# The end of a mixture-of-experts stage: who adds the last two arrays of expert sums, and on which queues they are loaded

## The chip, the cores and the metric

The kernel runs on one core of a Trainium2 chip. The metric is the device time of one execution in microseconds (us). The core's engines are called PE (matrix multiplications), DVE (vector engine), ACT (scalar engine), Pool and SP; each works through its own list of instructions in order, and they meet only at semaphores. SP, ACT and Pool also issue DMA transfers, each on a queue of its own.

## The reference

The program is a two-layer decoder on `x` of shape (8, 112, 512): self-attention, cross-attention and a mixture of experts in layer 0, then self-attention, cross-attention and a dense feed-forward in layer 1, each added to `x` behind a layer norm. Only the end of layer 0 matters here:

```python
def _L0_ffn_ref(hidden_states, ...):
    ...
    g = jnp.einsum('th,ehi->tei', t, Wg)
    u = jnp.einsum('th,ehi->tei', t, Wu)
    act = jax.nn.silu(g) * u
    moe = jnp.einsum('tei,te,eih->th', act, wfull, Wd)
    shared = jax.nn.silu(t @ Wsg) * (t @ Wsu) @ Wsd
    return resid + (moe + shared).reshape(B, S, H)
```

There are 32 experts, each token takes 8 of them, and there is one shared expert for all tokens. Its result goes into `x + ...`, and the next layer begins with `_layernorm(x)`.

## The kernel before, in words

The tensor `x` lies in SBUF as `[112, 8, 512]` floats: 112 positions on partitions, 8 batches, 512 features. `moe` (line 1553) gathers the tokens of each expert into 72 blocks (`NBLK`) of 128 rows, two experts' halves to a block. For each block PE forms gate and up (lines 2100, 2102) and the down projection (2129, 2131), DVE copies the result out of PSUM into `yb` (2029), and Pool scatters the rows with an adding DMA into arrays of sums in DRAM (`scatter`, lines 1730 to 1737). There are four such arrays: two pairs, an even and an odd one, each with one array for the upper and one for the lower half of a block. The odd pair is complete ten blocks before the end and is loaded and added early (`load_odd`, 1829, and `add_odd`, 2038, counted in `odd_done`). The even pair, `sums_dram[0]` and `sums_dram[1]`, is complete only when the last scatter has landed; its landings are counted in `summed[0]` and `summed[1]`.

The shared expert's batches 0 to 4 are worked before the blocks, batches 5 to 7 behind them. `prod_shared` (1864) and `add_shared` (1872) are DVE's part of it: the second adds a batch of PSUM to `x`.

The end of the stage, which the change touches, is this:

- `load_even` (1675) waits for one array's last scatter and issues four DMAs, one for each pair of batches, 448 KB each. SP calls it for `sums_dram[0]` into `y`, with the four semaphores `early_in` (1718). ACT calls it for `sums_dram[1]` into `x2`, which the profile names `f_x`, with the four semaphores `late_in` (1857); that call stands between two small pieces of ACT's work for the shared expert. The profile lists all eight DMAs at line 1678.
- DVE adds. `add_first(b)` (2055) waits for `early_in[b // 2]` and adds `y` to `x`. `add_last(b)` (2060) waits for `late_in[b // 2]` and adds `x2` to `x`, then waits for itself and forms the statistics of the next layer norm (`bn_stats`, 2065).
- DVE's order is written out by hand (lines 2067 to 2081): `add_first` for batches 0 to 5, `add_shared(6)`, `add_last` for 0 to 3, `add_shared(7)`, `add_first` for 6 and 7, `add_last` for 4 to 7.
- Pool has nothing to do behind its last scatter (1758).

All engines then meet at a barrier (line 91, at the end of the stage's semaphores), and the next stage starts with `b_norm`: DVE aggregates the statistics (160), Pool forms the reciprocal root (191), DVE normalises (172), PE transposes (218) and then multiplies (225 to 227).

Of the kernel before, what the change touches and what calls it, by code (L numbers as in the profile page):

```python
# [13 lines left out]
ALU = mybir.AluOpType  # L14
# [4 lines left out]
B, S, D = 8, 112, 512  # L19
# [16 lines left out]
NBLK = (NHALF + 1) // 2  # L36
# [1516 lines left out]
def moe(nc, g, name, x, x_back, x2, w, wr_dram, bias, consts_dram, w_dram, rows_dram, sums_dram):  # L1553


    with ExitStack() as ctx:
        def sb(n, shape, dt=F32):
            return ctx.enter_context(nc.sbuf_tensor(f"{name}_{n}", shape, dt))
# [18 lines left out]
        y = sb("y", [S, B, D])  # L1577
# [68 lines left out]
        early_in = [sem(f"early_in{h}") for h in range(B // 2)]  # L1646
        late_in = [sem(f"late_in{h}") for h in range(B // 2)]
        rows_in = [sem(f"rows_in{i}") for i in range(NR)]
        summed = [sem(f"summed{i}") for i in range(4)]
# [17 lines left out]
        def sums_of(n):  # L1667

            return n % 2 if n < NBLK - TAIL else 0

        def pairs_in(at, n):

            return sum(sums_of(m) == at for m in range(n))

        def load_even(e, i, into, arrived):
            e.wait_ge(summed[i], 16 * pairs_in(0, NBLK))
            for h in range(B // 2):
                e.dma_start(into[:, 2 * h:2 * h + 2, :],
                            sums_dram[i][2 * h * S:2 * (h + 1) * S, :].rearrange("(b s) d -> s b d", b=2)
                            ).then_inc(arrived[h], 16)  # L1680

        def unit_of(b):

            return b if b < FRONT else NBLK + b
# [5 lines left out]
        @block.sync  # L1690
        def _(sp):
            sp.dma_start(wr[:, :, :], wr_dram).then_inc(wr_in, 16)
            sp.dma_start(mc[:, :], consts_dram).then_inc(consts_in, 16)
            sp.dma_start(shared[:, :], w_dram[E_MOE]).then_inc(shared_in, 16)
            sp.wait_ge(zero_set, 1)
            sp.dma_start(rows_dram[T:TROWS, :], zero).then_inc(tail_set, 16)
            for i in range(4):
                sp.dma_start(sums_dram[i].rearrange("(a p) d -> p a d", p=P),
                             zero[:, 0:D].unsqueeze(1).broadcast_to([P, TROWS // P, D])).then_inc(sums_set, 16)
            for b in range(B):  # L1700
                sp.wait_ge(y_done, b + 1)
                sp.dma_start(rows_dram[b * S:(b + 1) * S, 0:D], y[:, b, :]).then_inc(rows_set, 16)
            sp.wait_ge(step, STEP_SHARE)
            sp.dma_start(rows_dram[0:T, D:HR].rearrange("(b s) e -> s b e", b=B), score[:, :, :]).then_inc(share_set, 16)
            sp.wait_ge(tabs_done, 4)
            for r in range(E_MOE):
                if r >= RING:
                    last = sp.value_load(ends[0:1, r - RING:r - RING + 1], min_val=0, max_val=NBLK)
                expert = sp.value_load(order[0:1, r:r + 1], min_val=0, max_val=E_MOE - 1)
                at = sp.value_load(slots_at[0:1, r:r + 1], min_val=0, max_val=RING * EW)  # L1710
                if r:
                    sp.wait_ge(ring_in, 16 * r)
                if r >= RING:
                    sp.wait_ge(dn_done, last + FRONT)
                sp.dma_start(ring[:, bass.ds(at, EW)], w_dram[bass.ds(expert, 1)].squeeze(0)).then_inc(ring_in, 16)
            sp.wait_ge(ring_in, 16 * E_MOE)
            sp.wait_ge(odd_done, B)
            load_even(sp, 0, y, [early_in[h] for h in range(B // 2)])

        @block.gpsimd  # L1720
        def _(pool):
            def gather(n):
                if n >= NR:
                    pool.wait_ge(prod_done, FRONT + n - NR + 1)
                    pool.wait_ge(bt_done, n - NR + 1)
                pool.indirect_dma_start(rows[n % NR][:, :], None, rows_dram[:, :],  # L1726
                                        bass.IndirectOffsetOnAxis(ap=idx[:, n:n + 1], axis=0)
                                        ).then_inc(rows_in[n % NR], 16)

            def scatter(n):  # L1730
                pool.wait_ge(yb_done, n + 1)
                at = sums_of(n)
                for i, places in ((2 * at, idx[0:HP, n:n + 1]), (2 * at + 1, upper_idx[:, n:n + 1])):
                    if pairs_in(at, n):
                        pool.wait_ge(summed[i], 16 * pairs_in(at, n))
                    pool.indirect_dma_start(sums_dram[i][:, :], bass.IndirectOffsetOnAxis(ap=places, axis=0),  # L1736
                                            yb[halves[i % 2], n % 2, :], None, compute_op=ALU.add).then_inc(summed[i], 16)

            pool.memset(zero, 0.0).then_inc(zero_set, 1)
            pool.wait_ge(ms_done, 1)  # L1740
            pool.tensor_tensor(rrms[:, :], ms[:, :], g.const("power")[0:S, :], ALU.pow).then_inc(rrms_done, 1)
            pool.wait_ge(y_done, B)
            pool.wait_ge(x_back, 16)
            for b in range(B):
                pool.tensor_tensor(x[:, b, :], x[:, b, :], x2[:, b, :], ALU.add).then_inc(x_done, 1)
            pool.wait_ge(idx_done, 3)
            pool.wait_ge(rows_set, 16 * B)
            pool.wait_ge(tail_set, 16)
            pool.wait_ge(share_set, 16)
            pool.wait_ge(sums_set, 64)  # L1750
            for n in range(3):
                gather(n)
            for n in range(NBLK):
                if n + 3 < NBLK:
                    gather(n + 3)
                if n:
                    scatter(n - 1)
            scatter(NBLK - 1)

        @block.scalar  # L1760
        def _(act):
# [5 lines left out]
            def collect_a(u):  # L1767
                act.wait_ge(at_done, u + 1)
                if u >= 2:
                    act.wait_ge(dn_done, u - 1)  # L1770
                act.activation(aT[:, u % 2, :, 0:S], ps_a[:, u % 2 * EI:(u % 2 + 1) * EI]
                               .rearrange("p (c s) -> p c s", c=NC)[:, :, 0:S], ACT.Copy).then_inc(aT_done, 1)
# [81 lines left out]
            collect_a(unit_of(FRONT))  # L1854
            silu_of(unit_of(FRONT + 1))
            act.wait_ge(odd_done, B)
            load_even(act, 1, x2, late_in)
            collect_a(unit_of(FRONT + 1))
            silu_of(unit_of(FRONT + 2))
            collect_a(unit_of(FRONT + 2))  # L1860
# [2 lines left out]
        def _(dve):  # L1863
            def prod_shared(b):
                u = unit_of(b)
                dve.wait_ge(silu_done, u + 1)
                if u >= 2:
                    dve.wait_ge(at_done, u - 1)
                dve.tensor_tensor(prod[0:S, u % 2, :], ps_gu[u % 2][0:S, EI:2 * EI], silu[0:S, u % 2, :],
                                  ALU.mult).then_inc(prod_done, 1)  # L1870
# [167 lines left out]
            def add_odd(b):  # L2038
                dve.wait_ge(odd_in, 32)
                dve.wait_ge(x_done, B)  # L2040
                if b < FRONT:
                    dve.wait_ge(add_done, b + 1)
                dve.tensor_tensor(x[:, b, :], x[:, b, :], y[:, b, :], ALU.add).then_inc(odd_first, 1)
                dve.wait_ge(odd_first, b + 1)
                dve.tensor_tensor(x[:, b, :], x[:, b, :], x2[:, b, :], ALU.add).then_inc(odd_done, 1)

            for n in range(NBLK):
# [4 lines left out]
                if n >= NBLK - 3:  # L2052
                    for b in range(3 * (n - NBLK + 3), min(3 * (n - NBLK + 3) + 3, B)):
                        add_odd(b)
            def add_first(b):
                dve.wait_ge(add_done, b + 1)
                dve.wait_ge(early_in[b // 2], 16)
                dve.tensor_tensor(x[:, b, :], x[:, b, :], y[:, b, :], ALU.add).then_inc(first_sum, 1)

            def add_last(b):  # L2060
                dve.wait_ge(late_in[b // 2], 16)
                dve.wait_ge(first_sum, b + 1)
                dve.tensor_tensor(x[:, b, :], x[:, b, :], x2[:, b, :], ALU.add).then_inc(total_sum, 1)
                dve.wait_ge(total_sum, b + 1)
                dve.bn_stats(g.stats[:, b, :], x[:, b, :])

# [2 lines left out]
            prod_shared(6)  # L2069
            add_shared(5)  # L2070
            prod_shared(7)
            for b in range(6):
                add_first(b)
            add_shared(6)
            for b in range(4):
                add_last(b)
            add_shared(7)
            add_first(6)
            add_first(7)
            for b in range(4, B):  # L2080
                add_last(b)

        @block.tensor
        def _(pe):
# [743 lines left out]
```

## Time and profile before

| what | value |
|---|---|
| three runs | 2422.39, 2433.91, 2434.66 us; median 2433.91 us |
| the profiled execution's own time | 2430.01 us |
| its span, first to last instruction | 2428.2 us |
| mean granted clock of TensorE in it | 0.956 of full speed |
| busy in the span | PE 2208.1 us (91%), DVE 1312.2 (54%), Pool 984.8 (41%), ACT 925.1 (38%) |
| instructions on Pool, on DVE | 787, 2358 |
| bytes moved by DMA | 194.38 MB |

The profile gives times from the start of the span. A row of a timeline has the start in us, the duration in us, the engine, the line of the kernel, the operation, the output and the inputs by name, their shapes, and how many instructions were merged; in square brackets stands the idle time of the engine before it and what ended that. For several merged instructions the duration runs from the first start to the last end. A queue named q1 carries what SP issues, q10 what ACT issues.

### The profile page before, as it was taken

The numbers are of one execution on the slowest core, as the hardware profiler recorded it, in microseconds if no ns is written. First come the engines' busy times: TensorE is split into PE (matmuls) and PEld (weight loads), VectorE is DVE, ScalarE is ACT, GpSimd is POOL, SyncE is SP. The second block draws the span as 40 slices with busy tenths as digits, with TensorE's granted clock in tenths as the row PEclk, the third lists the DMA queues.
The fourth block names the chain that finished last, engine by engine and source line by source line (L and its number), as shares of the span: only waits on it lengthen the run. The fifth ranks groups of instructions, "written<-read, shape, count | busy, mean of one in ns | idle before, by whom it ended". The sixth has DMA issues, their size and how long they took to land. (4 is left out here: it accounts for less than half of the span.)

```text
span 2428.2 us, 41046 instructions
## 1 busy us (share of the span) xinstructions
PE 2208.1 (91%) x15152; PEld 1588.1 (65%) x15152; DVE 1312.2 (54%) x2358; ACT 925.1 (38%) x1630; POOL 984.8 (41%) x787
## 2 busy tenths in 40 slices
PE   7889999697999999889999998697879999979997
PEld 6658777476888887643333333286657777759997
DVE  4554666557777777553333332686762666643333
ACT  1332222244445444236666665114533332322221
POOL 2333554356655564315666665253433110012220
PEclk9989999799999999989999999899999999979999
DMA  3002010121111110376666879620021000011110
GB/s 124 24 26 84 27 40 1 66 74 57 61 45 65 53 57 9 118 266 158 141 147 140 241 197 279 158 81 25 2 83 43 26 14 27 1 52 53 52 52 31
DMA packets 56909, 194.38 MB, mean 80 GB/s; under 512 B 8260, under 2 KB 8516, under 8 KB 49860
## 3 DMA queue, kind: packets, MB, share of 16 engines
q1 hardware_dynamic: 36660, 147.44, 17.9%
q0 software_dynamic: 17280, 38.94, 8.2%
q10 hardware_dynamic: 2784, 5.51, 0.8%
q8 instruction: 119, 1.95, 0.3%
q14 instruction: 66, 0.54, 0.1%
HBM read 158.70 MB, written 33.16 MB: 79 GB/s over the span
## 5 line engine op out<-in xcount | busy, mean ns | idle before, releaser
L2100 PE MATMUL bank<-m_ring,m_bT 128*64 x576 | 266.6, 606 | 3.5 <-DMA m_ring<-in_m_w 3.4
L2102 PE MATMUL bank<-m_upper,m_bT 128*64 128x512 f32 x576 | 266.6, 607 | 0.0
L2018 DVE SCALAR_TENSOR_TENSOR m_prod<-bank,m_slot_rows,m_silu 64x256 f32<-64x256 f32 x144 | 69.6, 483 | 274.0 <-ACT m_silu L1765 271.4
L2100 PEld LDWEIGHTS bank<-m_ring,m_bT 128*64 128x64 f32 x576 | 73.9, 138 | 142.4 <-issue 142.4
L1736 POOL DMA_INDIRECT m_sum<-m_yb,m_idx x72 | 102.8, 1428 | 143.0 <-DVE m_yb L2029 110.1
L1820 ACT ACTIVATE m_upper<-m_ring 128x1024 f32 x144 | 143.4, 1046 | 2.5 <-issue 2.4
L856 ACT ACTIVATE y_att_p_rows<-bank,y_att_n_top 112x375 f32<-112x375 f32 x128 | 71.6, 572 | 190.1 <-DVE y_att_n_top L898 190.1
L2129 PE MATMUL bank<-m_ring,m_aT 128*64 x288 | 135.4, 592 | 0.7 <-DVE m_aT L2035 0.7
L2131 PE MATMUL bank<-m_upper,m_aT 128*64 128x512 f32 x288 | 135.4, 593 | 0.0
L225 PE MATMUL bank<-f_hT_hi,f_w_hi 128*128 128x448 f32 x288 | 111.3, 387 | 10.9 <-DVE f_q L1391 3.1
L853 ACT ACTIVATE x_att_pT<-x_att_s_clip 125x336 f32<-125x336 f32 x128 | 55.3, 485 | 159.8 <-DVE x_att_s_clip L892 159.8
L1283 POOL TENSOR_TENSOR f_att_turned<-f_att_turned,consts 128x448 f32<-128x448 f32 x64 | 74.4, 1162 | 102.0 <-ACT f_att_turned L1333 102.0
L1826 ACT ACTIVATE m_upper<-m_ring 128x1024 f32 x72 | 76.1, 1057 | 99.6 <-PE bank L2131 99.6
L2317 POOL TENSOR_TENSOR z_w_lo<-z_raw,z_w_hi 128x1024 fp32r<-128x1024 f32 x21 | 50.3, 2394 | 149.4 <-ACT z_w_hi L2343 149.4
L1736 POOL DMA_INDIRECT m_sum<-m_yb,m_upper_idx x72 | 101.1, 1404 | 22.0 <-issue 19.8
L227 PE MATMUL bank<-f_hT_hi,f_w_lo 128*128 128x448 f32 x288 | 108.0, 375 | 0.0
L226 PE MATMUL bank<-f_hT_lo,f_w_hi 128*128 128x448 f32 x288 | 107.9, 375 | 0.0
L225 PE MATMUL bank<-f_att_wo_hi,f_att_oT_hi 128*112 128x512 f32 x256 | 104.2, 407 | 1.1 <-DVE f_att_oT_lo L1441 0.9
L1726 POOL DMA_INDIRECT m_slot_rows<-m_rows,m_idx x72 | 72.5, 1008 | 73.9 <-DVE m_upper_idx L1971 38.9
L226 PE MATMUL bank<-f_att_wo_lo,f_att_oT_hi 128*112 128x512 f32 x256 | 102.0, 398 | 0.0
L227 PE MATMUL bank<-f_att_wo_hi,f_att_oT_lo 128*112 128x512 f32 x256 | 101.5, 397 | 0.0
L225 PE MATMUL bank<-z_hT_hi,z_w_hi 128*128 128x448 f32 x256 | 95.1, 371 | 6.4 <-POOL z_w_lo L120 6.4
(498 smaller groups left out, 6197.4 us busy)
## 6 DMA issues: line engine op xcount, KB each, us to landing
m_ring<-in_m_w SPq DMA_DIRECT2D x32, 1536.0 KB, 7.9
f_raw<-in_f_wq SPq DMA_DIRECT2D x64, 256.0 KB, 2.6
z_raw<-in_z_w SPq DMA_DIRECT2D x7, 1536.0 KB, 6.3
f_att_wo_raw<-in_f_wo SPq DMA_DIRECT2D x16, 512.0 KB, 3.7
m_sum<-m_slot_rows SPq DMA_DIRECT2D x4, 2048.0 KB, 18.3
x_c_raw<-in_ctxT SPq DMA_DIRECT2D x8, 752.0 KB, 4.7
y_c_raw<-in_ctxT SPq DMA_DIRECT2D x8, 752.0 KB, 4.3
a_raw<-in_a_wqk SPq DMA_DIRECT2D x8, 256.0 KB, 4.1
```

Source lines behind the costliest of these rows:

```text
L225: pe.matmul(out, w_hi, x_hi, start=first, stop=False)
L226: pe.matmul(out, w_hi, x_lo, start=False, stop=False)
L227: return pe.matmul(out, w_lo, x_hi, start=False, stop=last)
L1283: pool.tensor_tensor(tokens(turned[:, i % 2, :]), tokens(turned[:, i % 2, :]), table(rope[1]), ALU.mult).then_inc(sin_done, 1)
L1726: pool.indirect_dma_start(rows[n % NR][:, :], None, rows_dram[:, :], bass.IndirectOffsetOnAxis(ap=idx[:, n:n + 1], axis=0)).then_inc(rows_ ...
L1736: pool.indirect_dma_start(sums_dram[i][:, :], bass.IndirectOffsetOnAxis(ap=places, axis=0), yb[halves[i % 2], n % 2, :], None, compute_op= ...
L1820: act.activation(upper[:, n % 2, i * KC * EI:(i + 1) * KC * EI], ring[:, bass.ds(slot + i * KC * EI, KC * EI)], ACT.Copy).then_inc(upper_d ...
L1826: act.activation(upper[:, n % 2, 2 * KC * EI:EW], ring[:, bass.ds(slot + 2 * KC * EI, NC * D)], ACT.Copy).then_inc(upper_done, 1)
L2100: pe.matmul(ps_gu[u % 2][0:HP, :], bT[:, n % 2, k, 0:HP], ring[:, bass.ds(slot + at, D)], start=(k == 0), stop=(k == KC - 1))
L2102: o = pe.matmul(ps_gu[u % 2][HP:P, :], bT[:, n % 2, k, HP:P], upper[:, n % 2, at:at + D], start=(k == 0), stop=(k == KC - 1))
L2129: pe.matmul(ps_d[u % 2][0:HP, :], aT[:, u % 2, c, 0:HP], ring[:, bass.ds(slot + at, D)], start=(c == 0), stop=(c == NC - 1))
L2131: o = pe.matmul(ps_d[u % 2][HP:P, :], aT[:, u % 2, c, HP:P], upper[:, n % 2, at:at + D], start=(c == 0), stop=(c == NC - 1))
```

## The change

SP now loads both arrays of sums for batch pairs 0 and 1 on its queue, and ACT both arrays for pairs 2 and 3 on its own. On each queue the two arrays alternate, pair by pair, and each DMA has its own array's wait ahead of it. Pool gets eight additions behind its last scatter: for each batch, in order, it waits for that batch's pair in both arrays and adds `x2` to `y`. DVE loses `add_first` and `add_last`; `add_even(b)` adds Pool's total to `x` and forms the statistics. DVE's order becomes `add_even` for batches 0 to 3, `add_shared(6)`, `add_shared(7)`, `add_even` for 4 to 7.

```diff
-        def load_even(e, i, into, arrived):
-            e.wait_ge(summed[i], 16 * pairs_in(0, NBLK))
-            for h in range(B // 2):
-                e.dma_start(into[:, 2 * h:2 * h + 2, :],
-                            sums_dram[i][2 * h * S:2 * (h + 1) * S, :].rearrange("(b s) d -> s b d", b=2)
-                            ).then_inc(arrived[h], 16)
+        def load_even(e, pairs):
+            for h in pairs:
+                for i, (into, arrived) in enumerate(((y, early_in), (x2, late_in))):
+                    e.wait_ge(summed[i], 16 * pairs_in(0, NBLK))
+                    e.dma_start(into[:, 2 * h:2 * h + 2, :],
+                                sums_dram[i][2 * h * S:2 * (h + 1) * S, :].rearrange("(b s) d -> s b d", b=2)
+                                ).then_inc(arrived[h], 16)
...
             sp.wait_ge(odd_done, B)
-            load_even(sp, 0, y, [early_in[h] for h in range(B // 2)])
+            load_even(sp, (0, 1))
...
             scatter(NBLK - 1)
+            for b in range(B):
+                pool.wait_ge(early_in[b // 2], 16)
+                pool.wait_ge(late_in[b // 2], 16)
+                pool.tensor_tensor(y[:, b, :], y[:, b, :], x2[:, b, :], ALU.add).then_inc(first_sum, 1)
...
             act.wait_ge(odd_done, B)
-            load_even(act, 1, x2, late_in)
+            load_even(act, (2, 3))
...
-            def add_first(b):
+            def add_even(b):
                 dve.wait_ge(add_done, b + 1)
-                dve.wait_ge(early_in[b // 2], 16)
-                dve.tensor_tensor(x[:, b, :], x[:, b, :], y[:, b, :], ALU.add).then_inc(first_sum, 1)
-
-            def add_last(b):
-                dve.wait_ge(late_in[b // 2], 16)
                 dve.wait_ge(first_sum, b + 1)
-                dve.tensor_tensor(x[:, b, :], x[:, b, :], x2[:, b, :], ALU.add).then_inc(total_sum, 1)
+                dve.tensor_tensor(x[:, b, :], x[:, b, :], y[:, b, :], ALU.add).then_inc(total_sum, 1)
                 dve.wait_ge(total_sum, b + 1)
                 dve.bn_stats(g.stats[:, b, :], x[:, b, :])
...
-            for b in range(6):
-                add_first(b)
+            for b in range(4):
+                add_even(b)
             add_shared(6)
-            for b in range(4):
-                add_last(b)
             add_shared(7)
-            add_first(6)
-            add_first(7)
             for b in range(4, B):
-                add_last(b)
+                add_even(b)
```

## Rows read from the trace of the kernel before

**Rows 1.** Waits from 1541 to 1580 us: who waited for whom, total, times, longest.
```profile
POOL b_norm_rstd L191 <- DVE b_norm_var L162: 27.3, 1, 27.3
...
PE bank L218 <- DVE b_norm_h L172: 19.2, 1, 19.2
```

**Rows 2.** Busy time by stretch: length, PE, PEld, DVE, ACT, Pool, clock, DMA share, GB/s.
```profile
1560.00:1575.60 15.60, 0.00 (x0) 0.00 (x0) 13.14 (x21) 0.00 (x0) 0.00 (x0) 0.57 0.36 88
```

**Rows 3.** Timeline of DVE from 1555 us to the barrier.
```profile
1555.63 2.49 DVE L2058 TENSOR_TENSOR x<-x,m_y 112x512 f32<-112x512 f32 x4
...
1561.99 0.69 DVE L2063 TENSOR_TENSOR x<-x,f_x 112x512 f32<-112x512 f32 x1 [1.02 <-DMA f_x<-m_sum]
...
1563.33 0.68 DVE L2063 TENSOR_TENSOR x<-x,f_x 112x512 f32<-112x512 f32 x1
...
1567.28 0.67 DVE L1878 TENSOR_TENSOR x<-bank,x 112x512 f32<-112x512 f32 x1
1567.87 1.28 DVE L2058 TENSOR_TENSOR x<-x,m_y 112x512 f32<-112x512 f32 x2
...
1573.75 0.69 DVE L2065 BATCH_NORM_STATS2 stats<-x 112x6 f32<-112x512 f32 x1
1575.63 0.64 DVE L160 BATCH_NORM_AGGREGATE b_norm_mv<-stats 112x2 f32<-112x6 f32 x8 [1.19 <-PEq L91]
```

**Rows 4.** Line 1678, loads of SP, then of ACT: durations, starts, issue to landing.
```profile
L1678 SPq DMA_DIRECT2D m_y<-m_sum x4: 344/476/496, 1549.8 to 1551.3; - x4
...
DMA to landing us min/median/max: 5.0/7.3/11.2
...
L1678 ACTq DMA_DIRECT2D f_x<-m_sum x4: 316/546/883, 1551.7 to 1553.4; - x4
...
DMA to landing us min/median/max: 10.3/12.0/13.1
```

**Rows 5.** DMA queues from 1551, 1555, 1558, 1562 us, 1 us each: packets, MB.
```profile
q1 hardware_dynamic: 45, 0.09, 60.5%
...
q1 hardware_dynamic: 124, 0.24, 100.7%
...
q10 hardware_dynamic: 71, 0.15, 55.2%
q1 hardware_dynamic: 64, 0.12, 49.1%
...
q10 hardware_dynamic: 133, 0.26, 106.0%
```

**Rows 6.** Line 1745, Pool's adds of one batch: ns min/median/max, first and last start.
```profile
L1745 POOL TENSOR_TENSOR x<-x,f_x x8: 1254/1258/1272, 1024.2 to 1032.7; 112x512 f32<-112x512 f32 x8
```

**Rows 7.** Timelines of Pool and DVE at the start of this stage.
```profile
1024.17 9.82 POOL L1745 TENSOR_TENSOR x<-x,f_x 112x512 f32<-112x512 f32 x8 [5.51 <-DVE m_y L1983]
...
1033.18 1.09 DVE L1890 TENSOR_TENSOR m_biased<-m_score,late_rows 112x256 f32<-112x256 f32 x1 [7.72 <-ACT m_score L1789]
...
1036.46 0.42 DVE L1899 TENSOR_TENSOR m_chosen<-m_biased,m_replaced 112x256 bf16<-112x256 f32 x1
```

**Rows 8.** Timelines of DVE and Pool at 486 us; line 435's durations (min/median/max).
```profile
485.96 2.50 DVE L435 TENSOR_TENSOR f_kT<-f_k_cosd,f_k_turned 128x448 f32<-128x448 f32 x2
...
486.33 1.65 POOL L375 TENSOR_TENSOR f_w_lo<-f_raw,f_w_hi 128x512 fp32r<-128x512 f32 x1
...
L435 DVE TENSOR_TENSOR b_qk<-b_proj_cosd,b_proj_turned x16: 610/968/4992, 1594.8 to 1634.0; 128x448 f32<-128x448 f32 x8, 128x448 f32 x8
```

**Rows 9.** Timelines of DVE and Pool at 1539 us.
```profile
1539.26 0.69 DVE L2043 TENSOR_TENSOR x<-x,m_y 112x512 f32<-112x512 f32 x1
...
1539.18 1.41 POOL L1736 DMA_INDIRECT m_sum<-m_yb,m_upper_idx  x1 [0.30 <-issue]
```

**Rows 10.** Timelines of DVE and Pool at 465 us.
```profile
465.69 5.39 DVE L178 SCALAR_TENSOR_TENSOR f_norm_y<-f_x,f_norm_rrms,late_rows 112x512 f32<-112x512 f32 x8
...
469.43 4.01 POOL L120 TENSOR_TENSOR f_w_lo<-f_raw,f_w_hi 128x512 fp32r<-128x512 f32 x2 [4.97 <-ACT f_w_hi L115]
```

## The prediction

> **What bounds the kernel now.** The stage's end runs from the last scatter's landing, at 1549.8 us, to the barrier before `b_norm`. I looked first at the waits of this stretch: Pool waits 27.3 us and PE 19.2 us for DVE [rows 1], so what DVE finishes last sets the time of everybody. The busy times agree: from 1560 to 1575.6 us PE, ACT and Pool do nothing and DVE is busy for 13.14 of 15.60 us [rows 2]. DVE's own timeline shows its last instruction, the statistics of batch 7, ending at 1573.75 + 0.69 = 1574.44 us; the barrier follows and `b_norm` starts at 1575.63 [rows 3]. Whatever this last statistics row moves by, the whole program moves by: all engines meet at the barrier.
>
> DVE itself has two limits there. Up to about 1562 it waits for loads: the first `add_last` starts only when its array has come [rows 3]. From then on it is simply full: one `add_last` with its statistics every 1563.33 - 1561.99 = 1.34 us, with an `add_shared` at 1567.28 and the last two `add_first`, 1.28 us, between [rows 3].
>
> The loads: SP's four leave at 1549.8 to 1551.3 us and land between 1549.8 + 5.0 = 1554.8 and 1551.3 + 11.2 = 1562.5; ACT's four leave at 1551.7 to 1553.4 and land between 1562.0 and 1566.5 [rows 4]. They move 0.24 to 0.27 MB per us. At 1555 only SP's queue moves, at 1558 the two queues move 64 and 71 packets, at 1562 only ACT's is left [rows 5]. So the second queue started behind the first one's backlog and then shared evenly.
>
> **The change, part by part.** *Adds leave DVE.* Eight `add_first` go. The first four, 2.49 us, lie in the time in which DVE waits for ACT's array anyway, and so do batches 4 and 5; their cover is the loads, and they cost nothing today. Only batches 6 and 7, 1.28 us, lie on the path [rows 3]. So the removal by itself is worth 1.3 us, not eight adds.
>
> *Adds come to Pool.* Eight of the same shape took 1.26 us each on Pool [rows 6], against 0.69 on DVE [rows 3]. They stand ahead of DVE now: DVE can't touch a batch before Pool has added it, and Pool can't before both arrays of its pair are there. Pool is free, its last scatter being issued before the loads. It has nothing queued behind the adds but the barrier.
>
> *The loads' order.* Eight DMAs as before, four on each queue. SP issues pair 0 of `y` at 1549.8; its other three are now behind the wait for the second array, and so are ACT's last three: they leave from 1551.7, when ACT's wait ended before [rows 4]. I cost that delay at nothing, because the two loads that leave at 1549.8 cover it: 0.9 MB at 0.27 MB per us is 3.4 us of work. In bytes the total is the same, 3.67 MB, and it ends as before at about 1566.5. But two queues that share evenly move along together. SP's queue holds pair 0 and pair 1, ACT's pairs 2 and 3; half of all bytes are through when pair 0 **and pair 2** land, the other half when pair 1 and pair 3 do. Half the bytes, 1.84 MB, are what SP's queue carried before, and they landed, shared in part, by 1562.5 at the latest; by the rates above, 0.09 MB until 1552 and the other 1.75 at 0.26 per us [rows 5], the bytes are through at 1558.7. A landing trails its bytes: the first load's 0.46 MB would be through at 1553.4 by the same count and landed at 1554.8. With these 1.4 us I take 1560. Pair 1 needs all of SP's bytes: between 1562.5, where SP's queue ended when it was nearly alone, and 1566.5. I take 1566.0, since equal shares are what rows 5 show.
>
> So Pool adds batches 0 and 1 at 1560 to 1562.5, DVE follows, and both stand until 1566.0. Batches 4 and 5 have arrived by then, but Pool takes batches in order, and so does DVE; `add_shared(6)` and `add_shared(7)` are queued behind batch 3 on DVE too. PE waits for neither of them.
>
> *From pair 1 on.* Pool's add of batch 2: 1.26. DVE's six remaining adds with statistics at 1.34: 8.0. Two `add_shared` at 0.67 [rows 3]: 1.3. That is 1566.0 + 10.6 = 1576.6 us, if the two engines don't disturb each other.
>
> *Do they?* A DVE add of two SBUF tensors, beside Pool's adds of two SBUF tensors, appears early in the stage: Pool's eight end at 1024.17 + 9.82 = 1033.99; DVE's add of 256 columns, ready at 1033.18, took 1.09 us instead of 0.42 and ended 0.28 us behind Pool's [rows 7]. In another stage two such adds of DVE took 2.50 us beside a running Pool, where the fastest took 0.61 each: 0.64 us more each, and the Pool instruction between them is stretched as well [rows 8]. On the other side, DVE's add beside Pool's scatter took its usual 0.69 [rows 9]. Both bounds are thus here, 0 and 0.64 per add; I take 0.64, as rows 7 and 8 are adds on both sides, like the new ones. After pair 1 Pool has six adds, 7.6 us, so four of DVE's six meet a Pool add: 4 x 0.64 = 2.6. The Trainium skill, page "SBUF — State Buffer", section "Who interferes with whom", says that a DVE instruction with two SBUF inputs contends with a GpSimd instruction that reads SBUF, and that the later one fully blocks. By it the sum is the one with the 2.6 us, and rows 7 and 8 agree; without it the sum would end at 1576.6.
>
> **The sum.** 1576.6 + 2.6 = 1579.2 us for the last statistics, against 1574.44 now: 4.8 us later. On the profiled execution, 2430.0 (span 2428.2 and 1.8 around it), that gives 2434.8. The median of the runs shown is 3.9 us above that execution, and with it I would say 2438.7; I give **2437 us**, between the two. About 0.5%, 12 us, is what a measurement of this kernel can tell from no change, so this counts as no change.
>
> **The rivals.**
> *DVE's relief wins.* If pair 1 lands early enough, or Pool and DVE don't meet, DVE's chain alone counts: batch 0 ready at 1558.7 + 1.26, eight batches at 1.34 and two `add_shared`: 1572.0, or 2.4 us earlier than now, 2427 to 2432. It needs pair 1 by about 1561. For it: SP's queue once ended by 1562.5 [rows 4]. Against it: that took four loads that left ahead of ACT's. Chance 0.2.
> *No collision.* As forecast without the 2.6 us: 2.2 us later, 2432 to 2436. Against it rows 7 and 8, for it row 9's scatter. Chance 0.1.
> *Pool keeps the way for all its adds.* An engine with instructions back to back may not let the other in at all: DVE's eight of 5.39 us kept Pool's first at 469.43 waiting until they ended, its two taking 4.01 us [rows 10]. Then DVE's batch 2 waits for all six of Pool's, 1566.0 + 7.6 = 1573.6, and 9.3 us follow: 1582.9, 8.5 us later, 2438 to 2442. Against it rows 8, where they alternate. Chance 0.15.
> *The two queues slow each other: slower than measurable.* If loads that alternate between arrays and queues from the start moved fewer bytes, pair 1 would come later and everything behind it. It decides from a pair 1 at 1574, that is 3.67 MB in 22 us, 0.17 MB per us; then the time is 2443 to 2447 or more. Against it: at 1558 both queues ran and moved 0.27 [rows 5]. Chance 0.05.
>
> **How the numbers follow.** The forecast has 0.5. The range runs from the relief on the profiled execution, 2430.0 - 2.4, rounded down to 2427, to the forecast's 8.5 us rival on the median, 2433.9 + 8.5, rounded up to 2443; it leaves out the fourth rival and stray runs like the 2422.4. All cases but the last lie within 12 us of the time before; since no row holds more than a few us to win here, faster by over 0.5% has 0.02, slower 0.05, no change 0.93.
>
> **What would show it.** In the profile after: `early_in` and `late_in` of pair 0 and pair 2 landing together near 1560, those of pairs 1 and 3 near 1566; a stand of Pool of some 3 us before batch 2; DVE's line of `add_even` at about 1.3 us as a median instead of 0.69 wherever Pool's add runs, with 0.69 where it doesn't; DVE's idle time between 1556 and 1561 grown; the last statistics at about 1579 and PE's first transpose as far behind it as now. The clock isn't part of the sum: it is at 0.57 of full speed over this stretch already [rows 2], and PE has no work there. It is wrong if pair 1 lands by 1561, or if DVE's adds keep 0.69 beside Pool's.

## The result and the profile after

The changed kernel took 2436.89 us (median of 19 runs, 2428.12 to 2443.59); the kernel before, run beside it, 2426.26 us (19 runs, 2420.03 to 2434.66). The ratio is 1.0041, 95% interval 1.0030 to 1.0052: 10 us longer, 7 to 13. The profiled execution took 2438.53 us, with a span of 2436.5 us.

All times of the stage below are counted from SP's first load of the last sums, called t0: 1549.81 us before [rows 4], 1546.94 after. Up to t0 the two kernels do the same.

The loads (lines of instructions: durations in ns, first and last start in us; then issue to landing) and what Pool did, from its timeline and the lines of its closing drain:

```profile
L1679 SPq DMA_DIRECT2D m_y<-m_sum x2: 345/398/450, 1546.9 to 1549.0; - x2
L1679 SPq DMA_DIRECT2D f_x<-m_sum x2: 326/482/637, 1548.6 to 1549.4; - x2
...
DMA to landing us min/median/max: 7.0/9.8/13.7
L1679 ACTq DMA_DIRECT2D m_y<-m_sum x2: 371/422/473, 1546.9 to 1549.0; - x2
L1679 ACTq DMA_DIRECT2D f_x<-m_sum x2: 362/502/642, 1548.6 to 1549.5; - x2
...
DMA to landing us min/median/max: 7.2/10.4/13.9
...
1557.10 2.48 POOL L1763 TENSOR_TENSOR m_y<-m_y,f_x 112x512 f32<-112x512 f32 x2 [10.81 <-DMA f_x<-m_sum]
1563.26 8.72 POOL L1763 TENSOR_TENSOR m_y<-m_y,f_x 112x512 f32<-112x512 f32 x6 [3.68 <-DMA f_x<-m_sum]
...
L1556 POOLq DRAIN  x1: 16871/16871/16871, 1563.7 to 1563.7; - x1
```

Pair 0 is complete when Pool starts, at 1557.10 - 1546.9 = t0 + 10.2; pair 1 at 1563.26, t0 + 16.4; between them Pool stands for 3.68 us. The two queues share soon after the start: in the view of the DMA queues they move 55 and 56 packets in the microsecond from 1549, and in that from 1558 nearly as many each:

```profile
q10 hardware_dynamic: 73, 0.14, 54.8%
q1 hardware_dynamic: 76, 0.13, 52.6%
```

DVE's timeline, answering to [rows 3]:

```profile
1558.47 1.66 DVE L2063 TENSOR_TENSOR x<-x,m_y 112x512 f32<-112x512 f32 x1 [6.31 <-POOL m_y L1763]
...
1560.78 0.68 DVE L2063 TENSOR_TENSOR x<-x,m_y 112x512 f32<-112x512 f32 x1
...
1564.63 1.67 DVE L2063 TENSOR_TENSOR x<-x,m_y 112x512 f32<-112x512 f32 x1 [2.45 <-POOL m_y L1763]
...
1566.94 1.03 DVE L2063 TENSOR_TENSOR x<-x,m_y 112x512 f32<-112x512 f32 x1
...
1568.61 1.27 DVE L1883 TENSOR_TENSOR x<-bank,x 112x512 f32<-112x512 f32 x2
1569.80 1.06 DVE L2063 TENSOR_TENSOR x<-x,m_y 112x512 f32<-112x512 f32 x1
...
1571.50 1.03 DVE L2063 TENSOR_TENSOR x<-x,m_y 112x512 f32<-112x512 f32 x1
...
1573.18 0.68 DVE L2063 TENSOR_TENSOR x<-x,m_y 112x512 f32<-112x512 f32 x1
...
1575.21 0.69 DVE L2065 BATCH_NORM_STATS2 stats<-x 112x6 f32<-112x512 f32 x1
1581.75 0.64 DVE L160 BATCH_NORM_AGGREGATE b_norm_mv<-stats 112x2 f32<-112x6 f32 x8 [5.85 <-PEq L91]
```

The last statistics end at 1575.90, t0 + 28.96; before it was 1574.44, t0 + 24.63. That is 4.3 us. But `b_norm` starts at 1581.75, t0 + 34.8, against t0 + 25.8 [rows 3]: the stage is **9.0 us** longer, and the other 4.7 lie between DVE's last instruction and the barrier, where DVE was idle for 5.85 us instead of 1.19 (the number in square brackets at line 160). From 1575.90 to 1581.75 no engine counts as busy; in the table of windows (columns as in [rows 2]) the 0.55 us of the second row are the last of the statistics and the first of `b_norm`:

```profile
1560.00:1575.60 15.60, 0.00 (x0) 0.00 (x0) 12.88 (x18) 0.00 (x0) 8.72 (x6) 0.50 0.14 37
1575.60:1582.00 6.40, 0.00 (x0) 0.00 (x0) 0.55 (x5) 0.00 (x0) 0.00 (x0) 0.50 0.00 0
```

What all wait for is an instruction that is not counted as busy: the drain with which Pool closes the stage's block (line 1556, the last row of the loads' fence). It ends at 1563.7 + 16.9 = 1580.6, which is 8.6 us behind the end of Pool's last add, 1563.26 + 8.72 = 1571.98. The row itself is longer, 16.9 us, because it begins while Pool is still adding; so what counts here is where it ends behind Pool's last instruction. Before, it was there too, behind Pool's last scatter:

```profile
1547.89 1.41 POOL L1736 DMA_INDIRECT m_sum<-m_yb,m_upper_idx  x1 [0.30 <-issue]
...
L1556 POOLq DRAIN  x1: 10597/10597/10597, 1547.3 to 1547.3; - x1
```

It ended at 1557.9, again 8.6 us behind the end of that scatter, at 1549.30, and DVE worked on until 1574.44: nobody saw it.

### The profile page after: what moved, and what is told of

It reads as the page before. It is cut to its first block and busy times, and to the rows that moved or that the text cites. A ratio compares the mean times of both kernels' runs of the same rounds, so it can differ in the third digit from the quotient of the medians.

```text
span 2436.5 us, 41046 instructions
## 1 busy us (share of the span) xinstructions
PE 2213.1 (91%) x15152; PEld 1595.0 (65%) x15152; DVE 1310.5 (54%) x2350; ACT 927.1 (38%) x1630; POOL 994.8 (41%) x795
```

## The experiments

**Theory A.** The 9.0 us are two costs: the order in which the pairs land and are worked (4.3), and the 8.6 us of Pool's closing drain, which the adds move to the end (4.7 of them in the open). Rivals are named in each expectation.

Each execution's whole time varies by more than these costs: over the kernels of the table below t0 lies between 1540.7 and 1549.8 us (e11 apart, whose drains hold up the loop), and from the start of `b_norm` to the end it takes 852.2 to 859.4 us, in stretches that the edits don't touch. So each kernel's stage is read from its trace, from t0 on, and the ratio stands beside it. The stage scatters as well: before, e2, e8, e9 and e11 have the same loads and the same work of DVE, and their last statistics end between t0 + 24.1 and t0 + 25.1. So a difference of under 1 us between two rows tells nothing by itself.

| kernel | last statistics end | `b_norm` starts | ratio to before (95% interval) |
|---|---|---|---|
| before | t0 + 24.6 | t0 + 25.8 | 1 |
| after | 29.0 | 34.8 | 1.0041 (1.0030 to 1.0052) |
| e1 early drain | 29.0 | 30.1 | 1.0015 (1.0000 to 1.0030) |
| e2 late Pool | 24.9 | 34.1 | 1.0027 (1.0009 to 1.0045) |
| e3 pairs only | 29.0 | 30.2 | 1.0014 (0.9999 to 1.0029) |
| e4 Pool only | 27.2 | 33.1 | 1.0057 (1.0039 to 1.0075) |
| e10 the same again | 28.1 | 33.9 | 1.0019 (1.0001 to 1.0038) |
| e5 order of arrival | 25.2 | 26.3 | 1.0003 (0.9984 to 1.0022) |
| e6 DVE's order | 25.1 | 26.3 | 1.0012 (0.9988 to 1.0035) |
| e7 no meeting | 26.9 | 28.1 | one run |
| e8 half drain | 24.1 | 33.3 | one run |
| e9 two scatters | 24.1 | 25.3 | one run |
| e11 many drains | 25.1 | 30.1 | one run |

### The drain

**e1, early drain.** The changed kernel, in which Pool drains ahead of its adds.

```diff
             scatter(NBLK - 1)
+            pool.drain()
             for b in range(B):
                 pool.wait_ge(early_in[b // 2], 16)
```

> The changed kernel with one explicit drain on Pool between its last scatter and its eight adds. Times from SP's first load of the end (t0). Theory A (the drain that closes the stage costs Pool 8.6 us because of the indirect DMAs issued since the last drain, and in the changed kernel it starts only behind the adds): the early drain runs from about t0 - 0.6 to t0 + 8.0, before pair 0 lands at t0 + 10.1, the closing one takes well under 1 us behind Pool's last add, the last statistics stay at t0 + 29.0, b_norm starts 1.2 us behind them at about t0 + 30.2 instead of t0 + 34.8; about 4.6 us faster than the changed kernel, still 4.4 slower than before (ratio 1.002). Theory B (the 8.6 us belong to the end of the stage itself, or to Pool's adds): both drains are paid, b_norm stays at t0 + 34.8 and the ratio at 1.004.

The new drain's line, the closing drain's, and the start of `b_norm`:

```profile
L1760 POOLq DRAIN  x1: 10644/10644/10644, 1542.5 to 1542.5; - x1
...
L1556 POOLq DRAIN  x1: 8322/8322/8322, 1562.0 to 1562.0; - x1
...
1575.33 0.64 DVE L160 BATCH_NORM_AGGREGATE b_norm_mv<-stats 112x2 f32<-112x6 f32 x8 [1.17 <-PEq L91]
```

The early drain ends at 1542.5 + 10.6 = 1553.1, in the time in which Pool waits for the loads; the closing one ends at 1570.3, with Pool's last add, and costs nothing. The last statistics are where they were, t0 + 29.0, and `b_norm` follows 1.17 us behind: one instruction, with no work taken away, gives back 4.7 us of the stage.

**e2, late Pool.** The kernel before, in which Pool waits at its end until DVE has made all totals.

```diff
             scatter(NBLK - 1)
+            pool.wait_ge(total_sum, B)
```

> The kernel before with one more wait and nothing else: Pool, behind its last scatter, waits for DVE's eighth total. No add moves, no load moves. Theory A: the closing drain of Pool starts only then, at t0 + 23.9, takes 8.6 us and releases the barrier at about t0 + 32.5; b_norm starts at t0 + 33.6 instead of t0 + 25.8, 7.8 us slower than before (ratio 1.003). Theory B (the drain's time runs from the last scatter, or comes from the adds): nothing changes, ratio 1.000.

```profile
L1556 POOLq DRAIN  x1: 8584/8584/8584, 1570.0 to 1570.0; - x1
...
1579.72 0.64 DVE L160 BATCH_NORM_AGGREGATE b_norm_mv<-stats 112x2 f32<-112x6 f32 x8 [9.21 <-PEq L91]
```

No add moved, no load moved; a wait of Pool's made the stage 8.3 us longer. The drain takes its 8.6 us although Pool's last scatter was issued more than 20 us earlier, and had landed before the loads of the sums could start, so it isn't transfers under way that it waits for. Nor does every closing drain of Pool's take this long: in the stage ahead of this one, where Pool issues no indirect transfers, it runs in the kernel before from 996.4 us for 1.0 us, to the end of Pool's last instruction at 996.46 + 0.93 = 997.39. What is it, then? The block has issued 216 indirect transfers on Pool, 72 gathers and 144 scatters.

**e8, half drain.** The late Pool, and one more drain in the middle of the blocks; 112 indirect transfers lie ahead of it and 104 behind.

```diff
                 if n:
                     scatter(n - 1)
+                if n == NBLK // 2:
+                    pool.drain()
             scatter(NBLK - 1)
             pool.wait_ge(total_sum, B)
```

> The kernel with the late Pool (Pool held until all totals are done), with one more drain of Pool's in the middle of the block loop, behind half of its indirect gathers and scatters. Theory F (a drain's 8.6 us go with the number of indirect transfers that Pool issued since its drain before): the closing drain ends 4.3 us behind Pool's last work instead of 8.6, the batch norm starts at t0+29.8. Rival G (a fixed cost of the first drain behind any indirect transfer, or of those still under way): 8.6 us again, t0+34.1.

```profile
L1556 POOLq DRAIN  x1: 8542/8542/8542, 1570.6 to 1570.6; - x1
```

8.5 us, not 4.3: theory F missed. The drain in the middle ended 9.2 us behind the Pool instruction ahead of it, with 112 transfers behind it and some of them still under way.

**e9, two scatters.** The late Pool, with the additional drain just ahead of the last block's scatter.

```diff
+            pool.drain()
             scatter(NBLK - 1)
             pool.wait_ge(total_sum, B)
```

> The kernel with the late Pool, with one more drain of Pool's just ahead of the last block's scatter, so that only that block's two indirect scatters lie between this drain and the closing one. Theory G (a drain costs the same 8.6 us behind any indirect transfer issued since the drain before, however many): the closing drain takes 8.4 to 8.7 us again, with the batch norm at t0+34 (t0 is SP's first load, which itself comes later by what the new drain holds the last scatter back). Theory F (the cost goes with the number of transfers): 0.1 to 0.3 us, the batch norm 1.2 us behind the last statistics, at t0+25.8.

```profile
L1556 POOLq DRAIN  x1: 213/213/213, 1571.5 to 1571.5; - x1
```

0.2 us, not 8.6: theory G missed as well. The number does count, but not in proportion up to 216.

**e11, many drains.** The late Pool, with seven drains in the block loop.

```diff
                 if n:
                     scatter(n - 1)
+                if n in (10, 11, 13, 17, 25, 37, 53):
+                    pool.drain()
             scatter(NBLK - 1)
             pool.wait_ge(total_sum, B)
```

> The kernel with the late Pool, with seven more drains of Pool's in the block loop, behind the scatters of blocks 9, 10, 12, 16, 24, 36 and 52. Between two of them lie 34 (the first), then 3, 6, 12, 24, 36 and 48 indirect transfers, gathers and scatters together, and 53 before the closing one. Measured is how far each drain ends behind the end of the Pool instruction ahead of it. Theory F (the cost goes with the number, 8.6 us / 216 = 40 ns each): 1.4, 0.1, 0.2, 0.5, 1.0, 1.4, 1.9 us and 2.1 for the closing one. Theory G (the whole 8.6 us whenever a gather is among them, the last block's two scatters having had none behind their drain): 8.6 at all eight. Theory S (it rises with the number and then stays, as 2 transfers took 0.2 us, some 107 took 8.5 and 216 took 8.6): at 80 ns each, 8.5 / 107, that is 2.7, 0.2, 0.5, 1.0, 1.9, 2.9, 3.8 and 4.2, and steeper by as much as it stops rising below 107.

```profile
L1556 POOLq DRAIN  x1: 4372/4372/4372, 1583.8 to 1583.8; - x1
```

Four closing drains find Pool idle (e2, e8, e9 and this one), and the three with the fewest transfers give a line: 0.213 us for 2 transfers, 4.372 for 53, 8.542 for 104. The steps are (4.372 - 0.213) / 51 = 0.082 us each and (8.542 - 4.372) / 51 = 0.082 again. With 216 it is 8.584, so above 104 it stops rising. That is theory S, with the end of the rise near 104. The seven drains inside the loop ended 2.5 to 4.4 us behind the Pool instruction ahead of them for 6 to 48 transfers, 3.6 for 34, and 6.9 for 3; transfers were still under way there, and how the two parts mix was not taken apart. Counted in rows (a gather has 128, a scatter 64) the same two steps would be 0.98 and 0.96 ns a row; the count of transfers fits better, but the mix of gathers and scatters was nearly the same in both steps, so no run separates the two. Why it stops rising, and what Pool does in 0.08 us per transfer, no run here shows.

### The loads and the adds

**e3, pairs only.** The kernel before with the changed loads alone; DVE makes both adds as before.

```diff
...
-            load_even(sp, 0, y, [early_in[h] for h in range(B // 2)])
+            load_even(sp, (0, 1))
...
-            load_even(act, 1, x2, late_in)
+            load_even(act, (2, 3))
```

> The kernel before with the changed loads alone (pairs 0 and 1 of both arrays on SP's queue, 2 and 3 on ACT's); DVE does both adds in its old order. Theory A (the order of landing costs the time on DVE): pair 1 of the first array lands at t0 + 13.4 instead of t0 + 6.8, add_first of batches 2 to 5 stands behind it, the last statistics end at about t0 + 29.2 instead of t0 + 24.6, the barrier takes its 1.2 us: 4.6 us slower than before (ratio 1.002). Theory B (Pool's adds and the ports cost it, the loads don't matter): t0 + 24.6 as before.

```profile
1559.80 2.50 DVE L2059 TENSOR_TENSOR x<-x,m_y 112x512 f32<-112x512 f32 x4 [3.96 <-DMA m_y<-m_sum]
...
1562.82 0.68 DVE L2064 TENSOR_TENSOR x<-x,f_x 112x512 f32<-112x512 f32 x1
...
1574.57 0.69 DVE L2066 BATCH_NORM_STATS2 stats<-x 112x6 f32<-112x512 f32 x1
1576.45 0.64 DVE L160 BATCH_NORM_AGGREGATE b_norm_mv<-stats 112x2 f32<-112x6 f32 x8 [1.19 <-PEq L91]
```

DVE's first adds, in the order 0, 1, 2, 3, stand 3.96 us for batches 2 and 3. The first last add starts at 1562.82, t0 + 16.5, against t0 + 12.2 before [rows 3], and the end is later by as much. The new order of landing alone costs 4.3 us, as much as the whole change does up to the last statistics: within the scatter of 1 us, Pool's relief of DVE and the two engines' meetings cancel.

**e4 and e10, Pool only.** The changed adds with the loads of before; the same kernel in two sets of runs.

```diff
...
-            load_even(sp, (0, 1))
+            load_even(sp, 0, y, early_in)
...
-            load_even(act, (2, 3))
+            load_even(act, 1, x2, late_in)
```

> The changed kernel with the loads of before (the first array on SP's queue, the second on ACT's); Pool's adds and DVE's totals as changed. Theory A (landing order, meetings at the ports, and the drain each cost their own): pair 0 is complete at t0 + 12.2 and pair 3 at t0 + 16.7, Pool is hardly ever without work from there, DVE and Pool go in step at about 1.66 us a batch, the last statistics end at about t0 + 27.5, 1.5 earlier than in the changed kernel; Pool's last add ends at about t0 + 24, its drain at t0 + 32.7, and b_norm starts at about t0 + 33.8, 8 us slower than before (ratio 1.003). Theory B (no drain behind the adds, no meetings): last statistics at about t0 + 25, b_norm at t0 + 26.2, ratio 1.000.

> The kernel with Pool's adds alone once more (the loads as before). Theory A (its stage is 7.2 us longer than before, and what its six runs showed beyond that is the scatter of the stretches ahead of and behind the stage): ratio 1.002 to 1.004. Rival H (Pool's adds cost something outside the stage as well): 1.005 to 1.007 again.

```profile
1558.33 12.06 POOL L1762 TENSOR_TENSOR m_y<-m_y,f_x 112x512 f32<-112x512 f32 x8 [11.74 <-DMA f_x<-m_sum]
...
1580.15 0.64 DVE L160 BATCH_NORM_AGGREGATE b_norm_mv<-stats 112x2 f32<-112x6 f32 x8 [5.85 <-PEq L91]
```

That is e4. Pool has no gap any more, its eight adds take 12.06 us against the 9.82 of eight undisturbed ones [rows 7], and DVE's last statistics come at t0 + 27.2 (28.1 in e10, where the loads landed 0.9 us later). The closing drain shows again: 5.85 us of DVE's idle time ahead of the barrier. The two sets, of 6 and of 12 runs and on two different chips, gave 1.0057 and 1.0019 for one and the same kernel, with intervals that don't meet; so two such sets can differ by 0.4%, and rival H, to which e4's ratio pointed, is not supported. The stages, +7.2 and +8.1 us, are 0.30% and 0.33%.

**e5, order of arrival.** The early drain, with the batches in the order in which their pairs land, on Pool and on DVE; both shared terms go ahead of the adds.

```diff
+        ARRIVAL = (0, 1, 4, 5, 2, 3, 6, 7)
...
             pool.drain()
-            for b in range(B):
+            for b in ARRIVAL:
                 pool.wait_ge(early_in[b // 2], 16)
...
-            for b in range(4):
-                add_even(b)
             add_shared(6)
             add_shared(7)
-            for b in range(4, B):
+            for b in ARRIVAL:
                 add_even(b)
```

> The kernel of the early drain, with the batches taken in the order in which their pairs land (0, 1, 4, 5, 2, 3, 6, 7), by Pool and by DVE, and the totals of 6 and 7 behind batch 7's shared term as before. Theory A (the 4.3 us that the statistics come later are paid to the order of the work alone: batches 2 and 3 are taken second and land last): Pool has added batches 4 and 5 before pairs 1 and 3 land at t0+16.2 (t0 is SP's first load), four batches are left behind that, the last statistics end at t0+24.5 to t0+25.5 and the batch norm starts 1.2 us behind them; 3.5 to 4.4 us earlier than the early drain alone, ratio to the kernel before 0.999 to 1.001. Rival C (Pool's own chain and the meetings of the two engines in the sum rows set the end, whatever lands when): last statistics at t0+28 to t0+29, ratio 1.0015 as with the early drain alone.

Pool's timeline, and the end of DVE's:

```profile
1550.38 5.82 POOL L1766 TENSOR_TENSOR m_y<-m_y,f_x 112x512 f32<-112x512 f32 x4 [10.29 <-DMA f_x<-m_sum]
1556.99 6.27 POOL L1766 TENSOR_TENSOR m_y<-m_y,f_x 112x512 f32<-112x512 f32 x4 [0.79 <-DMA f_x<-m_sum]
...
1565.17 0.69 DVE L2068 BATCH_NORM_STATS2 stats<-x 112x6 f32<-112x512 f32 x1
1567.04 0.64 DVE L160 BATCH_NORM_AGGREGATE b_norm_mv<-stats 112x2 f32<-112x6 f32 x8 [1.17 <-PEq L91]
```

Pool's stand of 3.68 us is down to 0.79, the last statistics end at t0 + 25.2, and `b_norm` starts at t0 + 26.3. With the early drain and this order the change is within 0.5 us of the kernel before, in the stage, and 1.0003 in time. It isn't better. The 3.8 us against e1 need not all be the order of the batches: the two shared terms, 1.27 us, lay behind pair 1 in the kernel after and now run while DVE waits for pair 0. No run has one without the other.

**e6, DVE's order.** The kernel before, without Pool's adds; the last two pairs of `y` held back, and the first adds of 4 and 5 moved behind the last adds of 0 and 1.

```diff
...
-            load_even(sp, 0, y, [early_in[h] for h in range(B // 2)])
+            load_even(sp, 0, y, early_in, (0, 1))
+            sp.wait_ge(summed[1], 16 * pairs_in(0, NBLK))
+            load_even(sp, 0, y, early_in, (2, 3))
...
-            for b in range(6):
+            for b in range(4):
                 add_first(b)
             add_shared(6)
-            for b in range(4):
-                add_last(b)
+            add_last(0)
+            add_last(1)
             add_shared(7)
+            add_first(4)
+            add_first(5)
+            add_last(2)
+            add_last(3)
             add_first(6)
```

> The kernel before, without Pool's adds: SP loads the first two pairs of y, then waits for x's last scatters and loads the other two pairs behind that, and DVE takes the last adds of 0 and 1, batch 7's shared term, and only then the first adds of 4 and 5, so that less is left for batches 6 and 7 behind the last landing. Theory A (the end is set by what DVE has to do behind the landings, and DVE alone does it at 0.42 to 0.61 us an add): pair 0 of x lands near t0+10 instead of t0+12.2, the last statistics end near t0+23.5 against t0+24.63 before; ratio 0.9995, which the time can hardly show and the trace can. Rival D (the four pairs share one supply, and what is held back only lands later in its turn): the last pairs of y land behind t0+13, the last statistics end at t0+24.6 or later.

```profile
1559.89 0.69 DVE L2065 TENSOR_TENSOR x<-x,f_x 112x512 f32<-112x512 f32 x1 [1.40 <-DMA f_x<-m_sum]
...
1572.85 0.69 DVE L2067 BATCH_NORM_STATS2 stats<-x 112x6 f32<-112x512 f32 x1
```

A miss. The first last add starts at 1559.89 - 1548.4 = t0 + 11.5, against t0 + 12.2 before [rows 3]: 0.7 us earlier; but the same start lies between t0 + 11.6 and t0 + 12.4 in e2, e8 and e9, where nothing was done for it, so a gain isn't shown. The first adds of 4 and 5, 1.28 us, were free where they stood, in DVE's wait, and now lie behind it: from the first last add to the end of the last statistics it takes 13.65 us, against 12.45 before and 12.44 to 12.46 in e2, e8 and e9. These 1.2 us are the cost; the end is at t0 + 25.1, which by itself is within the scatter.

### The meetings

**e7, no meeting.** The early drain, with one operand of DVE's total taken from PSUM: it adds a bank to `y` in place of `x`, so the sum is another.

```diff
-                dve.tensor_tensor(x[:, b, :], x[:, b, :], y[:, b, :], ALU.add).then_inc(total_sum, 1)
+                dve.tensor_tensor(x[:, b, :], g.bank[0][0:S, :], y[:, b, :], ALU.add).then_inc(total_sum, 1)
```

> The kernel of the early drain, in which DVE's total adds a PSUM bank to y in place of x, so that the output is not the reference's; it reads one operand of SBUF in place of two. Theory A (the totals of 1.03 and 1.66 us are DVE waiting for Pool's two-operand add on the way to SBUF): DVE's totals take about 0.7 us each and Pool's adds 1.26 or less, and the last statistics end near t0+26.8, 2.2 us earlier than with the early drain alone. Rival E (the totals are long for a reason of their own, not by the meeting of two SBUF operands): durations of 1.0 to 1.7 us as before, end at t0+29.

Pool's timeline, then two of DVE's totals that ran beside it:

```profile
1557.17 7.38 POOL L1764 TENSOR_TENSOR m_y<-m_y,f_x 112x512 f32<-112x512 f32 x6 [3.67 <-DMA f_x<-m_sum]
...
1558.53 0.69 DVE L2064 TENSOR_TENSOR x<-bank,m_y 112x512 f32<-112x512 f32 x1 [3.41 <-POOL m_y L1764]
...
1559.87 0.67 DVE L2064 TENSOR_TENSOR x<-bank,m_y 112x512 f32<-112x512 f32 x1
```

All eight totals take 0.67 to 0.69 us, Pool's six adds 7.38 instead of 8.72, and the last statistics end at t0 + 26.9, 2.1 us earlier than in e1. So the long totals are the meeting of two-operand adds in SBUF, on both engines. The Trainium skill, page "SBUF — State Buffer", section "Who interferes with whom", says that a DVE instruction with at most one SBUF input, outside its two-port modes, does not contend with GpSimd; this run agrees.

## Why the prediction was right, and where it was wrong

**The time and the range.** The number, 2437, is the median measured, and "no change" within 0.5% holds, at 1.0041. The agreement is luck: the working added some 3 us to a median of before of 2433.91, and the kernel before has a median of 2426.26 in the runs beside the change. So the starting point was 7.7 us too high and the increase 7.5 us too small, and the two cancel. The sum itself said 4.8 us; the stage shows 9.0. The interval, 1.0030 to 1.0052, leaves out 1; but e4 and e10 differ by as much for one kernel, so it is the stage that shows the loss.

**The loads: right.** Pairs 0 and 1 at t0 + 10.2 and + 16.2 were forecast, 10.2 and 16.4 came. Pool's stand of "some 3 us" is 3.68. The fourth rival, queues that slow each other, is out.

**Pool's adds and the meetings: right in kind, a little too dear.** Four of DVE's six totals behind pair 1 are long. Above 0.68 they take 0.99, 0.35, 0.38 and 0.35, together 2.07 us, against 4 x 0.64 = 2.6. The first is the long one: it starts at 1564.63, just behind the start of Pool's second add of the six, at 1564.5, and is drawn out past that add's end, at 1565.8. After that the two alternate, so the rival in which Pool keeps the way for all its adds falls. The rival without a collision would have ended at what e7 shows, t0 + 26.9.

**The end of DVE's work: right.** t0 + 28.96 against 24.63 is 4.3 us later; 4.8 was forecast. DVE's relief did not win, for the reason given: the removal is worth little, and the last pairs are late. e3 shows what the sum could not, that the order of landing alone costs as much.

**The step that failed** is the sentence on Pool, "It has nothing queued behind the adds but the barrier", and with it the one on which the sum was carried to the program, "Whatever this last statistics row moves by, the whole program moves by". The words on the kernel before say the same, that Pool has nothing to do behind its last scatter. Pool has its block's closing drain queued there. It ends 8.6 us behind Pool's last instruction after that many indirect transfers; before, these 8.6 us ran unseen under DVE's work, from 1549.3, and the adds moved them to 1571.98. So the barrier no longer followed DVE but Pool: 4.7 us, half of the loss. The prediction's own sign for this, PE's first transpose as far behind the last statistics as now, failed: `b_norm` follows them by 5.85 us instead of 1.19. The row was in the trace of before, under the line of the block, on Pool's sequencer; the views that were read list work that counts as busy, and a drain doesn't. The question that the prediction asked of every moved step, what is queued behind it on its engine, was asked of Pool and answered from the source, where the drain isn't written.

**Not settled.** What lies between the stage's 9.0 us and the ratio's 10, which is inside its interval; how much of e5's gain is the order of the batches; and what a drain does per transfer.

No version here beats the kernel before: e5, the best of those with Pool's adds, equals it within what the time and the stage can tell.

## What to carry to other kernels

When an idle engine gets work at the end of a stage, look on its queue for what closes the stage behind that work, drains above all, and at when that ended before: an engine whose last instruction is early may be hiding a long one. If Pool has issued many indirect transfers, drain it while it waits for something else, and only then give it more. And when loads are spread over two queues, take the work in the order of landing, not of index: e3 shows what the other order costs here, 4.3 us.

## What the runs showed that was not expected

- Pool's drain behind indirect transfers costs 0.082 us for each of them issued since its drain before, from 2 (0.213 us) to 104 (8.542 us), and no more from there to 216 (8.584 us); this with nothing under way, 20 us and more behind the last scatter, and with one gather to about two scatters.
- A drain that has nothing to settle costs nothing: the closing one of e1 ended with Pool's last add, 1570.3.
- Two sets of runs of the same kernel on two chips (e4, e10) gave ratios of 1.0057 and 1.0019 against the kernel before; for differences of this size the trace of the stage is the better witness.
